# A decoder layer's prologue: row copies in one piece, two softplus steps on GpSimd, dt first and z last in direction two

**Trace summary.** How to read it: one execution, slowest core, us unless ns; L and a number is a source line. 1 busy time by engine, 2 the same in 40 slices (tenths; PEclk the granted TensorE clock), 3 DMA queues, 4 the chain that set the end, 5 groups by cost and what they waited for, 6 DMA issues and landing times.

```text
span 1041.6 us, 17527 instructions
## 1 busy us (share of the span) xinstructions
PE 943.4 (91%) x6032; PEld 674.8 (65%) x6032; DVE 880.7 (85%) x1075; ACT 818.0 (79%) x1802; POOL 678.8 (65%) x432
## 2 busy tenths in 40 slices
PE   5994798998999989989899899978888999999995
PEld 3542555555665656656566566657777789899994
DVE  6798999999999999999999999767777764566663
ACT  3999998998998999989999993266666665677772
POOL 2000899999999999999999995584211016344432
PEclk9997799999999999999999999989999979999998
DMA  6001343334444433334444441341000008999963
GB/s 202 9 8 40 87 112 112 112 112 112 110 112 107 112 112 111 113 107 113 112 111 112 111 112 42 110 129 31 16 16 2 2 2 289 362 363 364 362 158 57
DMA packets 88207, 124.10 MB, mean 119 GB/s; under 512 B 11275, under 2 KB 81160, under 8 KB 88104
## 3 DMA queue, kind: packets, MB, share of 16 engines
q1 hardware_dynamic: 84008, 116.83, 37.8%
q0 software_dynamic: 4112, 6.16, 3.0%
HBM read 116.73 MB, written 7.86 MB: 120 GB/s over the span
## 4 chain that ended last, share of the span: by engine, by line
PE 54%; DVE 26%; issue 10%; ACT 6%; DMA 2%; DVEq 0%; POOLq 0%; POOL 0%; ACTq 0%
DVE states L1958 16%; PE ps L1386 15%; PE ps L1278 11%; PE ps L1748 6%; PE ps L1261 5%; DVE states L1936 4%; PE ps L1366 4%; PE ps L1533 3%; PE ps L1520 2%; DMA sums<-y_tile,token_of 2%; PE ps L1549 1%; ACT probs L1144 1%; PE ps L1374 1%; PE ps L1271 1%; PE ps L1568 1%
## 5 line engine op out<-in xcount | busy, mean ns | idle before, releaser
L770 POOL TENSOR_TENSOR states<-states,c_row 128x800 f32<-128x800 f32 x255 | 473.4, 1921 | 91.3 <-DVE states L1958 91.1
L1386 PE MATMUL ps<-states,ident 128*128 128x400 f32 x1024 | 382.1, 509 | 11.4 <-DVE u L1966 11.4
L1386 PEld LDWEIGHTS ps<-states,ident 128*128 128x128 f32 x1024 | 187.3, 193 | 117.2 <-DVE u L1966 12.7
L1958 DVE TENSOR_TENSOR_SCAN states<-sb_decay,ps 128x800 f32<-128x800 f32 x128 | 231.9, 1811 | 5.4 <-ACT sb_decay L1059 3.8
L1958 DVE TENSOR_TENSOR_SCAN states<-ps,states 128x800 f32<-128x800 f32 x128 | 230.1, 1798 | 1.1 <-ACT ps L1059 1.1
L1051 ACT ACTIVATE xT<-xn_tok,xT 100x256 f32<-100x256 f32 x512 | 216.4, 493 | 1.4 <-PE ps L1366 1.0
L1059 ACT ACTIVATE ps<-dt,neg_a 128x396 f32<-128x396 f32 x256 | 141.2, 583 | 45.1 <-DVE states L1958 44.2
L1366 PEld LDWEIGHTS ps<-ident,xT 100*128 100x128 f32 x1024 | 100.8, 145 | 82.6 <-issue 62.6
L1059 ACT ACTIVATE sb_decay<-dt,neg_a 128x396 f32<-128x396 f32 x256 | 144.4, 611 | 1.0 <-DVE states L1958 0.9
L1366 PE MATMUL ps<-ident,xT 100*128 100x100 f32 x1024 | 114.4, 256 | 30.6 <-DVE states L1958 17.6
L1144 ACT ACTIVATE probs<-ps,neg_max 100x361 f32<-100x361 f32 x128 | 70.8, 561 | 43.4 <-DVE neg_max L2075 43.4
(11 more groups left out here) (274 smaller groups left out, 1549.5 us busy)
## 6 DMA issues: line engine op xcount, KB each, us to landing
c_row<-rows SPq DMA_DIRECT2D x256, 200.0 KB, 3.1
w_tile<-in_w SPq DMA_DIRECT2D x40, 1024.0 KB, 12.4
b_row<-rows SPq DMA_DIRECT2D x32, 200.0 KB, 3.1
ctx<-in_ctxT SPq DMA_DIRECT2D x8, 361.0 KB, 3.5
win<-in_winT SPq DMA_DIRECT2D x2, 1024.0 KB, 11.2
shared_raw<-in_w SPq DMA_DIRECT2D x2, 1024.0 KB, 6.7
wout<-in_woutT SPq DMA_DIRECT2D x2, 512.0 KB, 6.5
side_sums<-blank_rows SPq DMA_DIRECT2D x8, 128.0 KB
```

What stands on the lines that cost most here:

```text
L770: nc.gpsimd.tensor_tensor(st, st, c_row[i % C_SLOTS][:].unsqueeze(1).broadcast_to([P, CP, TQ]), ALU.mult).then_inc(product_ready, 1)
L1386: mm = nc.tensor.matmul(ps[:, j, 0:TQ], ident[:], states[i % RING][:, j * TQ:(j + 1) * TQ], start=(n == 0), stop=(n == N - 1), skip_group_ ...
L1958: nc.vector.tensor_tensor_scan(st, rates, inflows, 0.0, ALU.mult, ALU.add).then_inc(scan_done, 1)
```

**Timings so far.**

| | before |
|---|---|
| median of 3 runs | 1045.79 us (1043.88 to 1049.41) |
| the profiled execution, span | 1041.6 us |
| PE busy | 943.4 us (91%) |
| VectorE (DVE) busy | 880.7 us (85%) |
| ScalarE (ACT) busy | 818.0 us (79%) |
| GpSimd (POOL) busy | 678.8 us (65%) |
| busy from 48 to 69 us: PE, DVE, ACT, POOL | 21.00, 16.03, 20.45, 0.00 us of 21 |
| busy from 69 to 90 us: PE, DVE, ACT, POOL | 18.41, 20.32, 20.46, 0.00 us of 21 |

**Computes.**

```python
xz = jnp.einsum('bld,ed->ble', x, Win)
u, z = jnp.split(xz, 2, axis=-1)
...
uc = _silu(uc)                                   # uc: convolution of u, 4 taps
x_dbl = jnp.einsum('bld,ed->ble', uc, Wx)        # 16 + 32 + 32 columns
dt = jax.nn.softplus(jnp.einsum('blr,dr->bld', x_dbl[..., :DT_RANK], Wdt) + bdt)
Bv = x_dbl[..., DT_RANK:DT_RANK + D_STATE]
Cv = x_dbl[..., DT_RANK + D_STATE:]
A = -jnp.exp(Alog)

def step(h, ins):
    dt_t, B_t, C_t, u_t = ins
    dA = jnp.exp(dt_t[..., None] * A)
    h = dA * h + (dt_t * u_t)[..., None] * B_t[:, None, :]
    y = jnp.einsum('bdn,bn->bd', h, C_t)
    return (h, y)
...
y = ys.transpose(1, 0, 2) + uc * Dp
y = y * _silu(z)
return jnp.einsum('bld,ed->ble', y, Wout)
```

**Modification.**

- The x product's 80 rows of a chunk are copied from PSUM by one ScalarE instruction, in place of three; B and C are stored to DRAM by one DMA in place of two.
- |v| is made by VectorE, in place of ScalarE; e - (1 + e - 1) and its addition to dt are made by GpSimd, in place of VectorE. VectorE's steps of neighbouring tiles are interleaved.
- Direction two makes its four dt tiles first and its four z tiles last, and ScalarE's SiLU reads those z tiles from PSUM, without a copy before it.
- ScalarE's order is written out, and the negation of the rates moves behind the second tile's steps on VectorE.

```diff
 def products_of(d):
-    early = [("z", c) for c in range(CT) if d == 0 and c < SILU_EARLY]
-    rest = []
-    for c in range(CT):
-        if ("z", c) not in early:
-            rest.append(("z", c))
-        rest.append(("dt", c))
+    steps = [("dt", c) for c in range(CT)]
+    if d:
+        return steps + [("z", c) for c in range(CT)]
+    early = [("z", c) for c in range(SILU_EARLY)]
+    rest = steps[:SILU_EARLY]
+    for c in range(SILU_EARLY, CT):
+        rest += [("z", c), steps[c]]
     return early + rest
...
             for d in range(DIRS):
-                sp.wait_ge(rows_ready, Q * (d + 1))
-                sp.dma_start(rows_dram[d][0], b_rows).then_inc(rows_stored, 16)
                 job_copied(sp, ("x", d, Q - 1))
-                sp.dma_start(rows_dram[d][1], c_rows[:]).then_inc(rows_stored, 16)
+                sp.dma_start(rows_dram[d].rearrange("w n t -> (w n) t"), x_rows[0:2 * N]).then_inc(rows_stored, 16)
...
+            def smaller_part(d, c):
+                e, l, g = dtu[d][:, c, :], dt_sb[d][:, c, :], d * CT + c + 1
+                pool.wait_ge(one_less_ready, g)
+                nc.gpsimd.tensor_tensor(e, e, raw_step[c], ALU.subtract).then_inc(soft_ready, 1)
+                pool.wait_ge(soft_ready, g)
+                nc.gpsimd.tensor_tensor(l, l, e, ALU.add).then_inc(dt_ready, 1)
+
+            for d in range(DIRS):
+                for c in range(CT):
+                    smaller_part(d, c)
...
                 for q in range(Q):
                     key = ("x", d, q)
-                    job_result(act, key)
-                    nc.scalar.activation(rank_sb[:, chunk(q)], bank(key)[2 * N:2 * N + R, 0:TQ], ACT.Copy
-                                         ).then_inc(rank_ready, 1)
-                    nc.scalar.activation(b_rows[:, chunk(q)], bank(key)[0:N, 0:TQ], ACT.Copy).then_inc(rows_ready, 1)
-                    copy_out(key, c_rows[:, chunk(q)], bank(key)[N:2 * N, 0:TQ])
...
+                    copy_out(key, x_rows[:, chunk(q)], bank(key)[0:2 * N + R, 0:TQ])
...
-                job_copied(act, ("dt", d, c, Q - 1))
-                nc.scalar.activation(e, v, ACT.Abs).then_inc(act_step, 1)
-                act.wait_ge(act_step, steps + 1)
+            def logarithm(d, c):
+                nonlocal steps
+                e = dtu[d][:, c, :]
+                act.wait_ge(abs_ready, d * CT + c + 1)
                 nc.scalar.activation(e, e, ACT.Exp, scale=-1.0).then_inc(act_step, 1)
...
-            for d in range(DIRS):
-                if d:
-                    copy_x(d)
-                for name, c in products_of(d):
-                    if name == "dt":
-                        softplus_parts(d, c)
-                    elif d or c >= SILU_EARLY:
-                        copy_gates(d, c)
-            for d in range(DIRS):
-                for c in range(CT):
-                    if d or c >= SILU_EARLY:
-                        silu_gates(d, c)
+            copy_step(0, 0)
+            copy_step(0, 1)
+            copy_gates(0, 2)
+            logarithm(0, 0)
+            copy_step(0, 2)
+            logarithm(0, 1)
+            copy_gates(0, 3)
+            copy_step(0, 3)
+            logarithm(0, 2)
+            copy_x(1)
+            logarithm(0, 3)
+            copy_step(1, 0)
+            copy_step(1, 1)
+            for c in range(CT):
+                logarithm(1, c)
+                if c + 2 < CT:
+                    copy_step(1, c + 2)
+            for c in range(SILU_EARLY, CT):
+                silu_gates(0, c)
+            for c in range(CT):
+                copy_gates(1, c, ACT.Silu)
...
+            def magnitude(d, c):
+                for q in range(Q):
+                    job_copied(dve, ("dt", d, c, q))
+                nc.vector.scalar_tensor_tensor(dtu[d][:, c, :], raw_step[c], -1.0, raw_step[c], ALU.mult, ALU.max
+                                               ).then_inc(abs_ready, 1)
+
+            def larger_part(d, c):
 
                 v, e, l = raw_step[c], dtu[d][:, c, :], dt_sb[d][:, c, :]
                 dve.wait_ge(log_ready, d * CT + c + 1)
                 step(nc.vector.scalar_tensor_tensor(l, v, 0.0, l, ALU.max, ALU.add))
-                step(nc.vector.tensor_scalar(v, e, 1.0, -1.0, ALU.add, ALU.add))
+                nc.vector.tensor_scalar(v, e, 1.0, -1.0, ALU.add, ALU.add).then_inc(one_less_ready, 1)
...
-                nc.vector.tensor_tensor(e, e, v, ALU.subtract).then_inc(soft_ready, 1)
-                dve.wait_ge(soft_ready, g)
-                nc.vector.tensor_tensor(l, l, e, ALU.add).then_inc(dt_ready, 1)
...
-            for d in range(DIRS):
-                dve.wait_ge(rows_ready, Q * (d + 1))
-                job_copied(dve, ("x", d, Q - 1))
-                split_rows(b_rows, b_parts[d], 2 * (d + 1))
-                for c in range(CT):
-                    step_size(d, c)
+            split_rows(0)
+            units = DIRS * CT
+            magnitude(0, 0)
+            for g in range(units + 1):
+                if g == CT - 1:
+                    split_rows(1)
+                if g + 1 < units:
+                    magnitude(*divmod(g + 1, CT))
+                if g < units:
+                    larger_part(*divmod(g, CT))
+                if g == 1:
+                    negate_rates()
+                if g:
+                    step_size(*divmod(g - 1, CT))
```

More of the change, by code:

```diff
@@ L248, in decoder_layer @@
         wx_sb = [sb(f"wx{d}", [P, CT, R + 2 * N], scope=mixing) for d in range(DIRS)]
-        wdt_sb = [sb(f"wdt{d}", [R, DI], scope=mixing) for d in range(DIRS)]
+        wdt_sb = [sb(f"wdt{d}", [2 * N + R, DI], scope=mixing) for d in range(DIRS)]
         diag_d = [sb(f"diag_d{d}", [P, CT, P], scope=mixing) for d in range(DIRS)]
@@ L269, in decoder_layer @@
         part_mid = sb("part_mid", [N, T], BF16, scope=early)
-        c_rows = sb("c_rows", [N, T], scope=early)
         early.close()
@@ L274, in decoder_layer @@
         xn_flat = xn_tok[:].rearrange("p b d -> p (b d)")
-        rank_sb, b_rows = xn_flat[0:R, 0:T], xn_flat[0:N, T:2 * T]
+        x_rows = xn_flat[0:2 * N + R, 0:T]
+        b_rows, rank_sb = x_rows[0:N], x_rows[2 * N:]
         states = [sb(f"states{r}", [P, W], scope=mixer) for r in range(RING)]
@@ L447, in decoder_layer @@
         conv_opened = sem("conv_opened")
-        rank_ready = sem("rank_ready")
-        rows_ready = sem("rows_ready")
+        abs_ready = sem("abs_ready")
+        one_less_ready = sem("one_less_ready")
         soft_ready = sem("soft_ready")
@@ L601, in _ @@
                 sp.dma_start(wx_sb[d][:], wxT[d].rearrange("(c p) e -> p c e", p=P)).then_inc(mixw_in, 16)
-                sp.dma_start(wdt_sb[d][:], wdtT[d]).then_inc(mixw_in, 16)
+                sp.dma_start(wdt_sb[d][2 * N:, :], wdtT[d]).then_inc(mixw_in, 16)
                 sp.dma_start(wout_sb[d][:], woutT[d].rearrange("(c p) e -> p c e", p=P)).then_inc(mixw_in, 16)
@@ L625, in _ @@
             job_result(sp, JOBS[LAST_OF_MIXER][0])
-            sp.wait_ge(rows_stored, 16 * 2 * DIRS)
+            sp.wait_ge(rows_stored, 16 * DIRS)
             sp.wait_ge(soft_ready, DIRS * CT)
@@ L966, in copy_x, with copy_step @@
                     act.wait_ge(parts_ready, d)
-                    act.wait_ge(rows_stored, 16 * 2 * d)
+                    act.wait_ge(rows_stored, 16 * d)
+                    job_result(act, ("dt", d - 1, CT - 1, Q - 1))
                 for q in range(Q):
                     key = ("x", d, q)
-                    job_result(act, key)
-                    nc.scalar.activation(rank_sb[:, chunk(q)], bank(key)[2 * N:2 * N + R, 0:TQ], ACT.Copy
-                                         ).then_inc(rank_ready, 1)
-                    nc.scalar.activation(b_rows[:, chunk(q)], bank(key)[0:N, 0:TQ], ACT.Copy).then_inc(rows_ready, 1)
-                    copy_out(key, c_rows[:, chunk(q)], bank(key)[N:2 * N, 0:TQ])
-            def softplus_parts(d, c):
-                nonlocal steps
-                v, e = raw_step[c], dtu[d][:, c, :]
+                    copy_out(key, x_rows[:, chunk(q)], bank(key)[0:2 * N + R, 0:TQ])
+            def copy_step(d, c):
                 if d:
@@ L984, in softplus_parts @@
                 for q in range(Q):
-                    copy_out(("dt", d, c, q), v[:, chunk(q)], bank(("dt", d, c, q))[:, 0:TQ], ACT.Identity,
+                    copy_out(("dt", d, c, q), raw_step[c][:, chunk(q)], bank(("dt", d, c, q))[:, 0:TQ], ACT.Identity,
                              bias=vec_sb[d][:, c, V_BDT:V_BDT + 1])
-                job_copied(act, ("dt", d, c, Q - 1))
-                nc.scalar.activation(e, v, ACT.Abs).then_inc(act_step, 1)
-                act.wait_ge(act_step, steps + 1)
+            def logarithm(d, c):
+                nonlocal steps
+                e = dtu[d][:, c, :]
+                act.wait_ge(abs_ready, d * CT + c + 1)
                 nc.scalar.activation(e, e, ACT.Exp, scale=-1.0).then_inc(act_step, 1)
-                act.wait_ge(act_step, steps + 2)
```

(39 more changed lines are left out.)

**Estimate beforehand.** ScalarE's prologue was taken to bound the first scan: 8.6 us off it, mostly given back through GpSimd, VectorE and later turns, so the scan starts near 100.5 instead of 101.76, gaining 1 to 2 us: 1043.8 us, range 1038.5 to 1048.5.

**Effect.** The kernel now needs 1.3% more time.

The kernel became slower: 1057.78 us median of 4 runs (1056.47 to 1059.81) against 1045.03 us (median of 4) for the kernel before beside it. The recorded ratio is 1.0132, with a 95% interval of 1.0108 to 1.0156; the two medians alone give 1.0122. The profiled execution has a span of 1056.6 us, against 1041.6.

A forecast was written before the change was run, and what follows sets the result against it.

The forecast's parts named there:

- The step that failed: Prologue, softplus: GpSimd takes two 128x800 steps a tile, 3.9 us there against 2.0 on VectorE, eight tiles ending near 95.
- The prediction's worst case: Before the first scan: PE runs the turns at half clock, GpSimd's steps take 2.4 us beside VectorE; time 1051 us.
- ScalarE alone was the path: Prologue from 68.83 us: ScalarE is the path to the first scan at 101.76; the change takes 8.6 us off it.
- the work behind the last silu grows by 1 to 2.5 us: Before the first scan: turns of b and dtu, formerly under the silus, wait for the last z; 1 to 2.5 us.
- VectorE reaches the split of the second direction's rows late: Prologue, VectorE in order: copies done near 68, store 1.8 us, split done near 73.2, ahead of the next Abs.
- The sum itself: Whole prologue: silus end at 93.8, scan starts near 100.5 instead of 101.76, a gain of 1 to 2 us.

**Why the prediction was wrong.**

The prediction was 1043.8 us, a gain of 1 to 2 us; measured were 1057.78 us, a loss of 1.3%.

**The main cause.** While GpSimd runs one of its two softplus steps, VectorE's steps are held: those with two SBUF inputs (Abs among them, which reads its tile twice) took up to 2.68 us in place of 0.99, and a tile of direction two took 6.7 us. The first scan moved from 101.8 to 117.5 us. With GpSimd's two steps replaced by fills of much the same length (4.27 against 4.85 us a tile), which read nothing, and the waits between the engines kept, VectorE's two-input steps took 0.99 us again, the scan started at 104.6 and the kernel took 1047.4 us. And in the kernel before, GpSimd additions on a spare tile, whose result nothing used, cost 14 us by themselves (1057.4 against 1043.3). So 12.9 of the 15.7 us are this holding, which the fills took away; the other 2.8 are the work behind the last silu.

**The step that failed.** The prediction costed GpSimd's two steps, "so a tile costs 3.9 us there, against 2.0 on VectorE", as if VectorE's own 0.99 us steps ran on beside them; only the waits between the two engines were counted. In fact the engines took turns, so that GpSimd's time was added to VectorE's in place of being taken off it. The last Abs, put near 85.5 us, ended at 100.9; the last logarithm, put near 87.3, ended at 102.7; GpSimd's eight tiles, put near 95, ended at 114.4. The prediction's worst case, 1051 us, had GpSimd's length right (2.4 us a step; 2.37 and 2.48 measured) and PE at half its clock, as it came, but not what GpSimd does to VectorE, so it was still too fast. The Trainium skill has this in "SBUF — State Buffer", section "Who interferes with whom": a VectorE instruction with two SBUF inputs contends with a GpSimd instruction that reads SBUF, but not with one that only writes it, and the pair of ports that the two engines share is an exclusive lock. The traces agree: VectorE's two-input step ended 0.85 us behind GpSimd's, and beside fills it kept its 0.99 us.

**That ScalarE alone was the path.** It was not. The prediction counted 8.6 us taken off ScalarE (row copies, Abs, the second pass over z) and looked for what gives it back; but before the change, from 69 to 90 us VectorE had been busy for 20.32 of 21 us as well. With Abs and the two steps put back, and only the row copies, the order of the products and the silu from PSUM kept, ScalarE ended its silus at 91.35, 4.6 us earlier than before, and the kernel took 1042.7 us against 1043.3: VectorE's 4.47 us a tile then set the end. With Abs on VectorE and the two steps there too, the tile took 5.4 us and the kernel 1054.9 us. So neither the Abs nor the two steps had a place to go: Abs went to an engine that was full, and the two steps, on GpSimd with Abs back on ScalarE, gave 1054.7 us.

**That the work behind the last silu grows by 1 to 2.5 us.** This was nearly right. From the end of the last silu to the first scan it took 8.64 us, against 5.81 before: 2.8 us. The 16 matmuls that turn b for the scan took 1.53 us in place of 0.89, with a granted clock of 0.50, the lower of its two levels (1.2 GHz), from 100 to 120 us, after PE had been idle for 14.6 us.

**That VectorE reaches the split of the second direction's rows late.** Right in kind, far off in size: the split of b into bf16 parts began at 74.7 us, behind steps that were held, and ended at 81.5, not 73.2, as two of its own were held too (2.25 and 2.54 us in place of 0.56 and 0.98).

**The sum itself.** Even by its own terms the gain was put too high: the silus' end at 93.8 us lies 2.15 us ahead of the 95.95 before, and 1 to 2.5 us more work behind them leaves at most 1.2 us, not 1 to 2.

**What to carry to other kernels.**

GpSimd was no spare engine for elementwise work beside a VectorE that is full of SBUF-to-SBUF steps: where GpSimd's step reads SBUF, count its time as VectorE's, and ask of every VectorE instruction in that stretch where its inputs lie. Two inputs in SBUF are not the only case: the tensor_scalar (up to 2.15 us in place of 0.58) and the cast of the split (2.25 in place of 0.56), with one input each, were held too. In the scan loop of this same kernel both engines are busy together at no cost seen. What differs there is that VectorE's products and scans take one input from PSUM; no run varied this alone. And before work is taken off the engine that the chain of waits names, look at who stands behind it: here VectorE, 0.14 us less busy in 21.

**What the runs showed of the hardware.**

Either engine can be the one that is held. Two places of the timeline of the kernel after:

```profile
67.02 1.92 POOL L775 TENSOR_TENSOR dtu<-dtu,u_pad 128x800 f32<-128x800 f32 x1 [0.52 <-DVE u_pad L1920]
...
67.13 2.66 DVE L1927 TENSOR_TENSOR dtu<-dt,u 128x800 f32<-128x800 f32 x1
...
84.00 0.98 DVE L1927 TENSOR_TENSOR dtu<-dt,u 128x800 f32<-128x800 f32 x1
84.16 2.55 POOL L775 TENSOR_TENSOR dtu<-dtu,u_pad 128x800 f32<-128x800 f32 x1 [5.47 <-DVE u_pad L1920]
```

The one that starts first keeps its usual length (1.92 us for GpSimd, 0.98 for VectorE), and the one 0.11 or 0.16 us behind it takes 2.66 or 2.55 us.

The same two engines get along in one stage and block each other in the next. Windows of the kernel after (busy us of PE, PEld, DVE, ACT, POOL, then PE's clock, DMA share, GB/s), the prologue and the scan loop:

```profile
69.00:90.00 21.00, 17.60 (x41) 8.74 (x41) 20.76 (x16) 9.23 (x15) 12.21 (x5) 0.84 0.04 10
120.00:240.00 120.00, 108.30 (x490) 66.55 (x491) 117.73 (x80) 110.94 (x238) 117.20 (x64) 0.94 0.40 107
```

And the page of the kernel after has, for the loop's product on VectorE, which reads one input from SBUF and one from PSUM:

```profile
L1971 DVE TENSOR_TENSOR states<-dtu,ps 128x800 f32<-128x800 f32 x96 | 92.3, 962 | 1.4 <-PE ps L1346 1.3
```

It takes 0.962 us with GpSimd busy for 117.2 of 120 us, against up to 2.68 us for a 128x800 step with both inputs in SBUF. A busy VectorE in a profile may thus be a held one: in the prologue it is busy for 20.76 of 21 us with 16 instructions, where it was 25 in 20.32 us before. A fill by GpSimd isn't quite free either: with the fills the tensor_scalar took 0.675 us in the mean in place of 0.576 and the first cast of the split 1.76 us in place of 0.56, though the two-input steps did not change.
